# Two graph layers on one core: accumulating DMAs replaced by engine work, a reordered opening, queue orders written out, and one subtraction moved from VectorE to GpSimd

## The chip, the cores and the metric

One core of one Trainium2 chip runs the whole program. The time is the device time of one execution in microseconds (us). The engines are TensorE (PE; its weight loads are PEld), VectorE (DVE), ScalarE (ACT), GpSimd (POOL) and SyncE (SP), which here only issues DMAs. Each engine takes its instructions in order; semaphores join them.

## What is computed

The input x has 8 batches of 1,024 rows and 256 columns; adj is 1,024 x 1,024.

```python
def _L0(x, adj, weight, bias):
    deg = adj.sum(axis=1)
    deg_inv_sqrt = jnp.where(deg > 0, jax.lax.rsqrt(deg), 0.0)
    norm_adj = adj * deg_inv_sqrt[:, None] * deg_inv_sqrt[None, :]
    support = jnp.einsum('bni,io->bno', x, weight)
    return jnp.einsum('nm,bmo->bno', norm_adj, support) + bias
def _L1(x, W, a, beta, mask):
    h = jnp.einsum('bnc,cf->bnf', x, W)
    s1 = jnp.einsum('bnf,f->bn', h, a[:F_, 0]); s2 = jnp.einsum('bnf,f->bn', h, a[F_:, 0])
    e = jax.nn.leaky_relu(s1[:, :, None] + s2[:, None, :], negative_slope=0.2)
    att = jax.nn.softmax(e * mask[None, :, :], axis=2)
    return jax.nn.elu(jnp.einsum('bij,bjf->bif', att, h) + beta * h)
h = jnp.maximum(_layernorm(x), 0.0); x = x + _L0(h, adj, ...)
h = jnp.maximum(_layernorm(x), 0.0); x = x + _L1(h, ..., adj)
```

## The kernel before

Rows lie on the 128 partitions: a batch is eight row tiles t, or four pairs j, or two halves k. Every matrix product takes float16 operands split into a rounded part (hi) and a remainder (lo) and adds hi by hi, hi by lo and lo by hi, so a float32 result costs three matmuls. The steps of a batch, by the names in the code: stats_1 (VectorE), rstd_1 and norm_1 (GpSimd), relu_1 and hi_1 (ScalarE), split_1 (GpSimd, h_lo = h_f - h_hi), turn_h1 (DMA transposes from SyncE), project_0 (TensorE, by W0), hi_g0 and lo_g0, mix (TensorE, by the transposed adjacency adjT), x1_stats_2 (VectorE: residual, statistics of the second normalization), norm_2, relu_2, hi_2, split_2, turn_h2, project_1 (by W1 and the two attention vectors), hi_g1, lo_g1, keep_s, spread_s2, then for each row tile relu (ScalarE), leaky_relu and mask_max (VectorE), exp (ScalarE), add_beta (VectorE: beta times the row sum onto the diagonal), hi_p (ScalarE), lo_p (VectorE: score - p_hi), turn_p (two DMA transposes), attend (TensorE), and for each pair elu (ScalarE), elu_sums (VectorE), add_out and store.

Two places use DMAs that add to what is in memory, issued by GpSimd: add_bias adds (bias - 1) to xin (L332), add_out adds the elu result to xmid (L338). mix carries the row factor of the adjacency in x1_stats_2 (dinv_out), and its column factor in h1 (sc1 = rs1 * dinv), so norm_1 of batch 0 waits for all degrees.

Each engine's order is a hand-written list `run(b, s, q)` of steps of three neighbouring batches, guarded by live(); `iterations` calls it for s = -1 and 0, in a loop of two passes with two calls each, and for s = 5 to 8. Before it stand the steps of the opening: loads, the transposition of adj on TensorE (adjT_hi on ScalarE, adjT_lo on VectorE), weights, degrees. pT, score and adj tiles are rings of four; xin and xmid have two buffers; g0 and mix share the two banks of mix_ps, project_1 has hw_ps, attend and spread_s2 tr_ps.

Of the kernel before, what the change touches and what calls it, by code (L numbers as in the profile page):

```python
# [30 lines left out]
def two_layers(nc, x, adj, w0, bias, w1, a, beta, out):  # L31
    with ExitStack() as ctx:
# [38 lines left out]
        bias_rows = sb("bias_rows", [P, C], F32)  # L71
# [11 lines left out]
        dinv_out = sb("dinv_out", [P, NT], F32)  # L83
# [19 lines left out]
        ones = s2_rows[:, 0:P]  # L103
        w0_raw = score[:, 0, 0:CT * C].rearrange("p (k c) -> p k c", k=CT)
        w1_raw = score[:, 0, CT * C:2 * CT * C].rearrange("p (k c) -> p k c", k=CT)
        a_rows = score[:, 1, 0:2 * C].rearrange("p (i c) -> p i c", i=2)
# [9 lines left out]
        small_loaded = sem("small_loaded")  # L116
        adj_loaded = [sem(f"adj_loaded_{cut}") for cut in range(ADJ_CUTS)]
        x_loaded = [sem(f"x_loaded_{parity}") for parity in range(2)]
        out_added = [sem(f"out_added_{j}") for j in range(PAIRS)]
        out_stored = [[sem(f"out_stored_{parity}_{j}") for j in range(PAIRS)] for parity in range(2)]  # L120
        consts, bias_ready, passed = map(sem, ("consts", "bias_ready", "passed"))
        wa_dot, wa_scaled, w_hi_made, wa_hi_made, w_split = map(sem, ("wa_dot", "wa_scaled", "w_hi_made", "wa_hi_made", "w_split"))
        deg_even, deg_odd, dinv_made = map(sem, ("deg_even", "deg_odd", "dinv_made"))
# [3 lines left out]
        biased = [sem(f"biased_{k}") for k in range(NK)]  # L127
# [14 lines left out]
        elu_exp, elu_relu, elu_sum = map(sem, ("elu_exp", "elu_relu", "elu_sum"))  # L142
# [26 lines left out]

        def halves(k):  # L170
            return slice(k * TK * CT, (k + 1) * TK * CT)
# [5 lines left out]
        def iterations(eng, run):  # L177

            run(-1, -1, 0)
            run(0, 0, 0)
# [4 lines left out]
            run(6, 6, 0)  # L187
            run(7, 7, 0)
            run(8, 8, 0)

        def live(s):
            return 0 <= s < B
# [4 lines left out]
        def _(sp):  # L197
# [15 lines left out]
            def turn_h1(bb, s, q, k):  # L213
# [3 lines left out]
                sp.dma_start_transpose(h1T_hi[:, halves(k), :], hi[:].rearrange("p t c -> p (t c)")).then_inc(h1T_hi_landed[k], 16)  # L217
                wait_first(sp, h1_split, NK * bb + k + 1)
# [748 lines left out]
```

## Time and profile before

| | us |
|---|---|
| median of three runs | 555.62 (554.9 to 563.6) |
| profiled execution | 560.99 |
| its span, first to last instruction | 559.1 |
| busy: PE / DVE / ACT / POOL | 461.3 / 441.3 / 406.9 / 213.0 |
| granted TensorE clock, share | 0.947 |

Busy times are sums over instructions; on PE and DVE neighbouring instructions overlap a little, so the sum can exceed what the clock on the wall gives. The busy share of a whole span is an average over stages with different limits.

### The profile page before, as it was taken

The page shows a single profiled execution, that of the slowest core. Times are in us where ns is not written, and L with a number is a line of the kernel's source. Part 1 is how long each engine was busy: PE and PEld are TensorE (multiplying, and loading weights), DVE is VectorE, ACT ScalarE, POOL GpSimd, SP SyncE. Part 2 cuts the span into 40 slices and gives each one's busy share as a digit, 9 for nine tenths or more (in the row PEclk, how much of TensorE's full clock was granted, in tenths as well). Part 3 has the DMA queues.
Part 4 walks back from the last instruction along what each step waited for, and adds up shares of the span by engine and source line. Part 5 has one row for each costly group of instructions (what it writes and reads, how often), then busy time and mean ns, then how long its engine had stood idle before and what let it go on. Part 6 is the DMA issues. An engine that isn't in the chain of part 4 may idle for free.

```text
span 559.1 us, 11473 instructions
## 1 busy us (share of the span) xinstructions
PE 461.3 (83%) x3968; PEld 395.9 (71%) x3968; DVE 441.3 (79%) x956; ACT 406.9 (73%) x667; POOL 213.0 (38%) x235
## 2 busy tenths in 40 slices
PE   2509958979999869985899989987999899976683
PEld 2307837868888758874788778875988798865462
DVE  3933344998998859997499899886999899889871
ACT  2752354798987858787488898876879896889761
POOL 2131452346353614563244744462355423420011
PEclk9958987999999989999899999998999999998878
DMA  8573661799899998999499989999698999879886
GB/s 293 222 98 53 81 159 26 120 162 217 145 196 177 191 136 156 184 210 142 87 175 207 220 141 176 198 217 160 135 172 166 166 175 151 152 131 182 143 158 142
DMA packets 234953, 89.77 MB, mean 161 GB/s; under 512 B 204432, under 2 KB 229648, under 8 KB 234896
## 3 DMA queue, kind: packets, MB, share of 16 engines
q1 hardware_dynamic: 220864, 71.33, 67.4%
q0 software_dynamic: 13056, 16.78, 20.4%
q10 hardware_dynamic: 976, 0.92, 0.5%
q8 instruction: 34, 0.56, 0.4%
q14 instruction: 23, 0.19, 0.1%
HBM read 13.50 MB, written 8.39 MB: 39 GB/s over the span
## 4 chain that ended last, share of the span: by engine, by line
PE 30%; DVE 26%; DMA 12%; SPq 11%; ACT 8%; issue 7%; POOL 4%; POOLq 0%; DVEq 0%; ACTq 0%
PE mix_ps L596 7%; PE mix_ps L598 6%; PE mix_ps L597 6%; DVE score L819 6%; DMA h1T_lo<-h_lo 5%; SPq L236 4%; DVE score L804 4%; DVE elu_neg L843 3%; DMA out_x<-xmid 3%; DVE score L824 3%; SPq L234 3%; ACT h_f L420 2%; PE tr_ps L672 2%; DVE st L730 2%; PE tr_ps L668 2%
## 5 line engine op out<-in xcount | busy, mean ns | idle before, releaser
L596 PE MATMUL mix_ps<-g_hi,adjT_hi 128*128 128x256 f16 x512 | 139.6, 273 | 0.8 <-DVE g_lo L753 0.8
L598 PE MATMUL mix_ps<-g_hi,adjT_lo 128*128 128x256 f16 x512 | 139.6, 273 | 0.0
L597 PE MATMUL mix_ps<-g_lo,adjT_hi 128*128 128x256 f16 x512 | 139.6, 273 | 0.0
L668 PE MATMUL tr_ps<-g_hi,pT_hi 128*128 128x256 f16 x512 | 119.4, 279 | 11.0 <-DMA pT_hi<-p_hi 11.0
L669 PE MATMUL tr_ps<-g_lo,pT_hi 128*128 128x256 f16 x512 | 119.5, 279 | 0.0
L482 ACT ACTIVATE p_hi<-score 128x1024 f16<-128x1024 f32 x64 | 67.7, 1058 | 38.1 <-DVE score L832 38.1
L819 DVE SCALAR_TENSOR_TENSOR score<-tr_ps,s_col,score 128x1024 f32<-128x1024 f32 x64 | 81.4, 1272 | 0.3 <-ACT score L467 0.3
L824 DVE CUSTOM_DVE_ANT_0 score<-score,adj_rows 128x1024 f32<-128x1024 f32 x64 | 79.3, 1239 | 0.9 <-DVE score L819 0.7
L804 DVE TENSOR_TENSOR score<-score,p_hi 128x1024 f16<-128x1024 f32 x64 | 77.6, 1213 | 0.6 <-ACT p_hi L482 0.6
L472 ACT ACTIVATE score<-score,neg_max 128x1024 f32<-128x1024 f32 x64 | 73.2, 1144 | 5.6 <-DVE neg_max L827 5.6
L338 POOL DMA_DIRECT2D xmid<-elu_neg x32 | 28.9, 904 | 124.7 <-DVE elu_neg L843 124.7
L467 ACT ACTIVATE score<-s_rows,s_col 128x1024 f32<-128x1024 f32 x64 | 72.3, 1147 | 3.5 <-DMA pT_lo<-score 3.5
L672 PE MATMUL tr_ps<-g_hi,pT_lo 128*128 128x256 f16 x512 | 68.0, 277 | 3.5 <-DMA pT_lo<-score 3.3
L668 PEld LDWEIGHTS tr_ps<-g_hi,pT_hi 128*128 128x128 f16 x512 | 51.1, 100 | 19.5 <-issue 9.4
L596 PE MATMUL mix_ps<-w_hi,h1T_hi 128*128 128x256 f16 x128 | 37.6, 293 | 32.3 <-DMA h1T_lo<-h_lo 29.4
L596 PE MATMUL hw_ps<-w_hi,h2T_hi 128*128 128x259 f16 x128 | 37.7, 295 | 25.6 <-DVE s_col L814 7.7
L672 PEld LDWEIGHTS tr_ps<-g_hi,pT_lo 128*128 128x128 f16 x512 | 50.8, 100 | 11.0 <-DMA pT_lo<-score 4.3
L669 PEld LDWEIGHTS tr_ps<-g_lo,pT_hi 128*128 128x128 f16 x512 | 51.1, 100 | 6.8
L596 PEld LDWEIGHTS mix_ps<-g_hi,adjT_hi 128*128 128x128 f16 x512 | 50.1, 98 | 7.1 <-DVE g_lo L753 1.3
L597 PEld LDWEIGHTS mix_ps<-g_lo,adjT_hi 128*128 128x128 f16 x512 | 50.1, 98 | 5.8
L598 PEld LDWEIGHTS mix_ps<-g_hi,adjT_lo 128*128 128x128 f16 x512 | 50.1, 98 | 5.7
L326 POOL TENSOR_TENSOR h_lo<-h_f,h_hi 128x1024 f16<-128x1024 f32 x16 | 34.4, 2149 | 43.5 <-ACT h_hi L453 43.5
(78 smaller groups left out, 898.7 us busy)
## 6 DMA issues: line engine op xcount, KB each, us to landing
xin<-in_x SPq DMA_DIRECT2D x8, 1024.0 KB, 6.3
xin<-bias_rows POOLq DMA_DIRECT2D x16, 512.0 KB, 7.7
xmid<-elu_neg POOLq DMA_DIRECT2D x32, 256.0 KB, 4.1
out_x<-xmid SPq DMA_DIRECT2D x32, 256.0 KB, 3.9
adj_rows<-in_adj SPq DMA_DIRECT2D x4, 1024.0 KB, 14.1
pT_hi<-p_hi SPq DMA_TRANSPOSE x64, 4.1
pT_lo<-score SPq DMA_TRANSPOSE x64, 3.6
score<-in_L_gnn_weight ACTq DMA_DIRECT2D x1, 256.0 KB, 5.1
```

The source lines that it names most:

```text
L467: act.activation(score[:, t % RING], s2_rows[:], ACT.Relu, bias=s_col[:, s % 2, t, 1:2], scale=4.0).then_inc(relu_made, 1)
L472: act.activation(score[:, t % RING], score[:, t % RING], ACT.Exp, bias=neg_max[:, t:t + 1], scale=SLOPE, accum_out=row_sum[:, s % 2, t:t + ...
L482: act.activation(p_hi[:, t % 2], score[:, t % RING], ACT.Copy).then_inc(p_hi_made, 1)
L596: pe.matmul(dst, left[0], right[0], start=first, stop=False)
L597: pe.matmul(dst, left[0], right[1], start=False, stop=False)
L598: return pe.matmul(dst, left[1], right[0], start=False, stop=last)
L668: pe.matmul(dst, pT_hi[:, r, m], g1_hi[:, s % 2, m], start=m == 0, stop=False)
L669: pe.matmul(dst, pT_hi[:, r, m], g1_lo[:, s % 2, m], start=False, stop=False)
L672: mm = pe.matmul(dst, pT_lo[:, r, m], g1_hi[:, s % 2, m], start=False, stop=m == NT - 1)
L804: dve.tensor_tensor(score[:, r, 0:N // 2].bitcast(F16), score[:, r], p_hi[:, t % 2], ALU.subtract).then_inc(p_split, 1)
L819: dve.scalar_tensor_tensor(score[:, t % RING], s2_ps, s_col[:, s % 2, t, 0:1], score[:, t % RING], ALU.add, ALU.add).then_inc(leaky, 1)
L824: dve.tensor_tensor_reduce(score[:, t % RING], score[:, t % RING], adj_rows[:, t], 1.0, LOWEST, ALU.mult, ALU.max, max5[:, t:t + 1]).then_ ...
```

## The change

Both accumulating DMAs go. The bias comes into mix as one more matmul for each row tile (bias_sum by bias_parts, the rounded part and the remainder of bias - 1), and add_out becomes a GpSimd addition on 512 columns. lo_p moves from VectorE to GpSimd. In the opening the row factor is multiplied into adj before it is transposed (scale_adj, eight VectorE steps), the column factor of batch 0 into its g0, so norm_1 of batch 0 needs no degrees; inverse roots are made for each of the four cuts of adj as it lands, and transposition, projection and the first mix are interleaved row tile by row tile. Other batches keep sc1 = rs1 * dinv. The residual and the elu sum take a pair in one instruction each. hi and lo transposes are separate steps of SyncE's list. The lists of all engines are written out anew, for the opening, for the loop (still two passes of two batches, now s = 1 to 4, then 5) and for the end.

```diff
-            def add_bias(bb, s, q, k):
...
-                pool.dma_start(xin[:, s % 2, rows], bias_rows[:].unsqueeze(1).broadcast_to([P, TK, C]),
-                               accum_op=ALU.add).then_inc(biased[k], 16)
...
             def add_out(bb, s, q, j):
                 slot = 2 * (j % 2)
-                wait_first(pool, elu_sum, NT * bb + 2 * j + 2)
-                pool.dma_start(xmid[:, s % 2, 2 * j:2 * j + 2], elu_neg[:, slot:slot + 2],
-                               accum_op=ALU.add).then_inc(out_added[j], 16)
+                wait_first(pool, elu_sum, PAIRS * bb + j + 1)
+                pool.tensor_tensor(xmid[:, s % 2, 2 * j:2 * j + 2].rearrange("p t c -> p (t c)"),
+                                   xmid[:, s % 2, 2 * j:2 * j + 2].rearrange("p t c -> p (t c)"),
+                                   elu_neg[:, slot:slot + 2].rearrange("p t c -> p (t c)"), ALU.add).then_inc(out_made, 1)
+
+            def lo_p(b, s, q, t):
+                r = t % RING
+                pool.wait_ge(p_hi_made, NT * b + t + 1)
+                pool.tensor_tensor(score[:, r, 0:N // 2].bitcast(F16), score[:, r], p_hi[:, t % 2],
+                                   ALU.subtract).then_inc(p_split, 1)
...
-                pool.tensor_tensor(sc1[:, t], rs1[:, t], dinv[:, t], ALU.mult).then_inc(sc1_made, 1)
+                if s == 0:
+                    pool.tensor_copy(sc1[:, t], rs1[:, t]).then_inc(sc1_made, 1)
+                else:
+                    pool.wait_ge(dinv_made, ADJ_CUTS)
+                    pool.tensor_tensor(sc1[:, t], rs1[:, t], dinv[:, t], ALU.mult).then_inc(sc1_made, 1)
...
+            def scale_adj(b, s, q, n):
+
+                dve.wait_ge(dinv_made, n // CUT + 1)
+                if n >= RING:
+                    dve.wait_ge(adjT_tr, n - RING + 1)
+                dve.tensor_scalar(adj_scaled[:, n % RING], adj_rows[:, n], dinv[:, n:n + 1], None, ALU.mult).then_inc(adj_scaled_made, 1)
...
+                    pe.matmul(mix_ps[:, j % 2, i * C:(i + 1) * C], bias_sum[:], bias_parts[:], start=True, stop=False)
...
-                for i, t in enumerate(tiles):
-                    dve.scalar_tensor_tensor(xmid[:, s % 2, t], mix_ps[:, j % 2, i * C:(i + 1) * C], dinv_out[:, t:t + 1],
-                                             xin[:, s % 2, t], ALU.mult, ALU.add).then_inc(x1_made, 1)
+                dve.scalar_tensor_tensor(xmid[:, s % 2, 2 * j:2 * j + 2].rearrange("p t c -> p (t c)"), mix_ps[:, j % 2],
+                                         1.0 / (ADJ_SCALE * W_SCALE), xin[:, s % 2, 2 * j:2 * j + 2].rearrange("p t c -> p (t c)"),
+                                         ALU.mult, ALU.add).then_inc(x1_made, 1)
...
+                lo_p(b - 1, s - 1, q, 5)
+                add_out(b - 1, s - 1, q, 0)
+                lo_p(b - 1, s - 1, q, 6)
+                add_out(b - 1, s - 1, q, 1)
+                lo_p(b - 1, s - 1, q, 7)
+                rstd_1(b + 2, s + 2, q, 0)
+                norm_1(b + 2, s + 2, q, 0)
+                lo_p(b, s, q, 0)
+                add_out(b - 1, s - 1, q, 2)
+                split_1(b + 2, s + 2, q, 0)
+                lo_p(b, s, q, 1)
+                norm_2(b + 1, s + 1, q, 0)
+                rstd_1(b + 2, s + 2, q, 1)
+                add_out(b - 1, s - 1, q, 3)
+                lo_p(b, s, q, 2)
+                norm_1(b + 2, s + 2, q, 1)
+                split_2(b + 1, s + 1, q, 0)
+                lo_p(b, s, q, 3)
+                norm_2(b + 1, s + 1, q, 1)
+                lo_p(b, s, q, 4)
+                split_2(b + 1, s + 1, q, 1)
+                split_1(b + 2, s + 2, q, 1)
...
+                mix(b + 1, s + 1, q, 2)
+                mix(b + 1, s + 1, q, 3)
+                attend(b, s, q, 0)
+                project_0(b + 2, s + 2, q, 0)
+                project_1(b + 1, s + 1, q, 0)
+                project_1(b + 1, s + 1, q, 1)
+                attend(b, s, q, 1)
+                attend(b, s, q, 2)
```

## Rows read from the trace of the kernel before

**Rows 1.** Stretch, length, busy time (count) of each engine, PE clock, DMA share, GB/s.

```profile
0.00:49.50 49.50, 17.01 (x112) 13.60 (x112) 25.27 (x47) 22.61 (x32) 10.90 (x25) 0.83 0.71 188
49.50:94.40 44.90, 36.70 (x298) 30.50 (x298) 17.58 (x64) 17.98 (x33) 17.51 (x25) 0.89 0.45 83
...
147.80:452.10 304.30, 276.56 (x2443) 240.18 (x2442) 265.32 (x575) 244.20 (x407) 136.25 (x138) 0.98 0.98 171
```

**Rows 2.** Timeline of TensorE where batch 7's mix begins: start, duration.

```profile
452.07 0.27 PE L596 MATMUL mix_ps<-g_hi,adjT_hi 128*128 128x256 f16 x1
452.18 0.27 PE L597 MATMUL mix_ps<-g_lo,adjT_hi 128*128 128x256 f16 x1
```

**Rows 3.** Timeline of VectorE around the one gap of a turn.

```profile
386.38 0.75 DVE L843 SCALAR_TENSOR_TENSOR elu_neg<-elu_neg,elu_pos 128x256 f32<-128x256 f32 x2
391.22 0.16 DVE L814 TENSOR_SCALAR s_col<-hw_ps 128x6 f32<-128x6 f32 x1 [4.09 <-ACT g_hi L458]
```

**Rows 4.** Waits (total us, times, longest), then a DMA queue's share.

```profile
PE mix_ps L596 <- DMA h1T_lo<-h_lo: 29.4, 5, 17.1
...
DVE xmid L790 <- DMA out_x<-xmid: 4.9, 6, 1.1
...
q0 software_dynamic: 13056, 16.78, 20.4%
```

**Rows 5.** Timelines of the opening by engine, then a queue's share from 34 to 45.

```profile
7.48 1.41 DVE L730 BATCH_NORM_STATS2 st<-xin 128x6 f32<-128x256 f32 x4 [7.48 <-DMA xin<-in_x]
...
9.70 1.04 POOL L292 TENSOR_TENSOR rs<-ve,neg_half 128x4 f32<-128x4 f32 x1
...
25.40 0.25 POOL L376 TENSOR_SCALAR deg_pos<-deg 128x8 f32<-128x8 f32 x1 [12.96 <-DVE deg L743]
...
29.13 2.07 ACT L420 ACTIVATE h_f<-xin,sh,sc 128x256 f32<-128x256 f32 x4 [2.75 <-POOL sh L303]
...
36.70 4.27 SPq L217 DMA_TRANSPOSE h1T_hi<-h_hi  x1
...
42.45 0.37 PE L596 MATMUL mix_ps<-w_hi,h1T_hi 128*128 128x256 f16 x1 [17.13 <-DMA h1T_lo<-h_lo]
...
49.56 0.28 PE L596 MATMUL mix_ps<-g_hi,adjT_hi 128*128 128x256 f16 x1
...
q0 software_dynamic: 1056, 1.05, 68.2%
```

**Rows 6.** Groups by line: busy us, mean ns, idle before.

```profile
L804 DVE TENSOR_TENSOR score<-score,p_hi 128x1024 f16<-128x1024 f32 x64 | 77.6, 1213 | 0.6 <-ACT p_hi L482 0.6
...
L843 DVE SCALAR_TENSOR_TENSOR elu_neg<-elu_neg,elu_pos 128x256 f32<-128x256 f32 x64 | 41.9, 688 | 8.6 <-ACT elu_pos L498 8.4
...
L326 POOL TENSOR_TENSOR h_lo<-h_f,h_hi 128x1024 f16<-128x1024 f32 x16 | 34.4, 2149 | 43.5 <-ACT h_hi L453 43.5
...
L790 DVE SCALAR_TENSOR_TENSOR xmid<-mix_ps,dinv_out,xin 128x256 f32<-128x256 f32 x64 | 28.0, 478 | 19.7 <-PE mix_ps L598 14.3 <-DMA out_x<-xmid 4.9 <-issue 0.4
```

**Rows 7.** Timelines of VectorE and GpSimd; then by line, ns min/median/max.

```profile
350.91 2.69 DVE L843 SCALAR_TENSOR_TENSOR elu_neg<-elu_neg,elu_pos 128x256 f32<-128x256 f32 x2
...
351.06 2.26 POOL L321 TENSOR_TENSOR h_lo<-h_f,h_hi 128x1024 f16<-128x1024 f32 x1
...
L843 DVE SCALAR_TENSOR_TENSOR elu_neg<-elu_neg,elu_pos x64: 404/418/2366, 134.7 to 552.4; 128x256 f32<-128x256 f32 x64
...
L824 DVE CUSTOM_DVE_ANT_0 score<-score,adj_rows x64: 1202/1218/2573, 97.5 to 537.1; 128x1024 f32<-128x1024 f32 x64
...
L832 DVE SCALAR_TENSOR_TENSOR score<-beta_ident,row_sum,score x64: 318/341/1231, 100.4 to 540.4; 128x128 f32<-128x128 f32 x64
```

**Rows 8.** Stretch of batch 7's attend starts; then VectorE and GpSimd at the end.

```profile
514.00:548.00 34.00, 25.14 (x169) 19.15 (x170) 26.20 (x48) 23.58 (x39) 3.42 (x4) 0.81 0.94 150
...
552.44 0.43 DVE L843 SCALAR_TENSOR_TENSOR elu_neg<-elu_neg,elu_pos 128x256 f32<-128x256 f32 x1 [0.30 <-ACT elu_pos L498]
...
553.16 0.86 POOL L338 DMA_DIRECT2D xmid<-elu_neg  x1 [5.92 <-DVE elu_neg L843]
```

More of the change, by code:

```diff
@@ new lines, in _ @@
+            norm_1(2, 2, 0, 1)
+            split_2(1, 1, 0, 1)
+            lo_p(0, 0, 0, 4)
+            split_1(2, 2, 0, 1)
+            batches(pool, run)
+            lo_p(5, 5, 0, 5)
+            add_out(5, 5, 0, 0)
+            lo_p(5, 5, 0, 6)
+            add_out(5, 5, 0, 1)
+            lo_p(5, 5, 0, 7)
+            lo_p(6, 6, 0, 0)
+            norm_2(7, 7, 0, 0)
+            add_out(5, 5, 0, 2)
+            lo_p(6, 6, 0, 1)
+            split_2(7, 7, 0, 0)
+            add_out(5, 5, 0, 3)
@@ new lines, in _ @@
+            lo_p(6, 6, 0, 2)
+            lo_p(6, 6, 0, 3)
+            norm_2(7, 7, 0, 1)
+            lo_p(6, 6, 0, 4)
+            split_2(7, 7, 0, 1)
+            lo_p(6, 6, 0, 5)
+            add_out(6, 6, 0, 0)
+            lo_p(6, 6, 0, 6)
+            add_out(6, 6, 0, 1)
+            lo_p(6, 6, 0, 7)
+            lo_p(7, 7, 0, 0)
+            lo_p(7, 7, 0, 1)
+            lo_p(7, 7, 0, 2)
+            lo_p(7, 7, 0, 3)
+            add_out(6, 6, 0, 2)
+            lo_p(7, 7, 0, 4)
+            lo_p(7, 7, 0, 5)
@@ new lines, in _ @@
+            batches(act, run)
+            hi_g0(7, 7, 0, 2)
+            keep_s2(6, 6, 0)
+            hi_g0(7, 7, 0, 3)
+            relu(6, 6, 0, 0)
+            relu(6, 6, 0, 1)
+            relu(6, 6, 0, 2)
+            exp(6, 6, 0, 0)
+            hi_p(6, 6, 0, 0)
+            exp(6, 6, 0, 1)
+            relu(6, 6, 0, 3)
+            hi_p(6, 6, 0, 1)
+            elu(5, 5, 0, 2)
+            relu(6, 6, 0, 4)
+            relu_2(7, 7, 0, 0)
+            hi_2(7, 7, 0, 0)
+            elu(5, 5, 0, 3)
@@ L714, in run @@
-                if live(s + 1):
-                    project_1(b + 1, s + 1, q, 6)
-                    project_1(b + 1, s + 1, q, 7)
-            pe.wait_ge(w_split, 3)
-            pe.wait_ge(adjT_lo_made, NT)
-            for j in range(PAIRS):
-                project_0(0, 0, 0, j)
-            iterations(pe, run)
+                spread_s2(b, s, q)
+                project_0(b + 1, s + 1, q, 3)
+                attend(b - 1, s - 1, q, 5)
+                mix(b + 1, s + 1, q, 0)
+                mix(b + 1, s + 1, q, 1)
@@ new lines, in _ @@
+            project_1(1, 1, 0, 2)
+            attend(0, 0, 0, 2)
+            project_1(1, 1, 0, 3)
+            project_0(2, 2, 0, 0)
+            project_0(2, 2, 0, 1)
+            attend(0, 0, 0, 3)
+            project_1(1, 1, 0, 4)
+            project_1(1, 1, 0, 5)
+            attend(0, 0, 0, 4)
+            project_1(1, 1, 0, 6)
+            project_1(1, 1, 0, 7)
+            project_0(2, 2, 0, 2)
+            batches(pe, run)
+            spread_s2(6, 6, 0)
+            project_0(7, 7, 0, 3)
```

1237 lines of the change are left out of this document (821 added, 416 removed).

## Prediction

> **What bounds the kernel now.** I read the stages first, then the largest groups, then the waits, and last the two ends of the span line by line. The execution has four parts: an opening of 49.5 us up to the first matrix product with the adjacency (a "mix"), a first turn of the pipeline, a repeating part, and a last part from the mix of batch 7 on [rows 1]. The repeating part holds five turns in 304.30 us, 60.9 us each. In one turn VectorE is busy 265.32/5 = 53.1 us, ScalarE 48.8, GpSimd 27.3, and the DMA share is 0.98. TensorE's 2,443 matmuls start 0.11 us apart when nothing holds them [rows 2]: about 53.3 us a turn. So VectorE and TensorE are level, 7 to 8 us below the period, with the DMA engines full. VectorE runs for some 52 us of a turn without a gap and then stands 4.09 us behind ScalarE [rows 3]; that gap begins at TensorE, which waited for h1T_lo (29.4 us in five waits, 17.13 of them in the opening) [rows 4, 5]. VectorE also waits 4.9 us for stores that must leave xmid. The repeating part is thus held by VectorE's own list and by transposes that stand in line on a full DMA.
>
> **Opening.** Today all degrees come first: GpSimd starts the degree chain at 25.40, ScalarE the first relu at 29.13, then come four transposes on SyncE, and TensorE is idle from 25.3 to 42.45 [rows 5]. One of these transposes takes 4.27 us to issue, because the accumulating bias DMA holds 68.2% of the DMA engines from 34 to 45. After the change the first normalization needs no degree: rs1 stands at 10.74, so relu_1 can run from about 12, and its transposes stand behind the input loads only. What is late next is VectorE's list, which starts at 7.48 when x lands. It is busy 25.27 us up to the first mix now [rows 1]. Operations of 1,024 columns take about 1.21 (p_lo, [rows 6]). By that, four adjT remainders are left for later (-4.8), two h1 remainders go to GpSimd (-2.4), and about 2.6 of work on W1 and the attention vectors follows later; eight row scalings come in (no row shows one; between half of 1.21 and 1.21; I take 1.2, having the same 1,024 float32 columns as p_lo: +9.6), half of the statistics of batch 1 (four of the row that begins at 7.48 and their aggregation: +1.7), and the bias split (+1). The sum is 27.8, hence 35, and with some 4 us of waits for the per-cut inverse roots on GpSimd (2 to 3 us each, as the chain from 25.40 to the relu) 39. So the first mix begins near 39 instead of 49.56. From there to the second mix pass 44.9 us [rows 1]: four adjT tiles are now turned inside it, which adds some 2 us, and batch 1 is normalized and transposed before it ends, which saves about as much. Gain 11 us; bounds 4 (VectorE and GpSimd block each other here too) and 16 (no waits).
>
> **The remainders p_lo on GpSimd.** VectorE loses 64 x 1.213 = 77.6 us [rows 6]. The two merged steps take less. Between 0.418 for 256 columns (an elu sum undisturbed, [rows 7]) and 1.213 for 1,024 lie 0.68 us for 512: 32 elu sums at 0.68 instead of 64 at 0.418, and 32 x1 at 0.68 instead of 28.0 us in all, together about 11 us less. On GpSimd the same subtraction on the same shape takes 2.15 us (h_lo), so eight of them and four additions of half the size (about 1.07 each, half of h_lo) add 21.5 us a turn; it stands at 27.3 now and loses its DMA issues, four of 0.86 [rows 8] and two for the bias: some 43 of a turn, not the bound as such.
>
> But the two engines exclude each other. At 350.91 two elu sums, 0.75 us when undisturbed, take 2.69, and the h_lo that began at 351.06 ends 0.3 us before them [rows 7]. All elu sums together take 41.9 us instead of 64 x 0.418 = 26.8. The longest mask (2.573 against 1.218) and the longest add_beta (1.231 against 0.341) also lie on an h_lo. This is 15.1 + 1.4 + 0.9 = 17.4 us of VectorE over 30 h_lo (16 of L326 and 14 of L321), 0.58 us each. With 64 such operations more and 32 of half the size, VectorE gets back 64 x 0.58 + 32 x 0.29 = 46 us. No row shows p_lo itself beside VectorE's list, so the price per operation lies between 0 and 1.95 us (longest elu sum less the median); I take 0.58, from the most similar operation under the orders shown. The Trainium skill (SBUF — State Buffer, section "Who interferes with whom") says that a VectorE instruction with two SBUF inputs and a GpSimd instruction that reads SBUF exclude each other for the whole instruction and that issue order decides who blocks; the rows agree (0.418 to 2.366 us for one elu sum), and by this rule alone each new subtraction may cost up to its own 2.15 us, which would be the first rival below.
>
> VectorE's net is -77.6 - 11 + 46 = -43 us over eight batches, 5.3 a turn: 53.1 becomes 47.8. TensorE gets eight matmuls a batch for the bias, 8 x 0.11 = 0.9 us: 54.2, now the longest list.
>
> **Accumulating DMAs.** They hold 20.4% of the DMA engines' time [rows 4]. Without them the share of a turn falls from 0.98 to about 0.78, the transposes have room, and an output tile goes from its elu sum through a 1.1 us addition to the store, where 0.86 us of issue and a transfer stood. These hide behind other work in most turns; what they free is the 12.3 us of TensorE waits for h1T_lo outside the opening and the 4.9 for stores, 17.2 in all. It belongs to the idle time of a turn, so I don't add it to the next term.
>
> **The orders, and the period.** The period can't go below TensorE's 54.2. All five queues get another order, each now issues the hi and lo transposes apart, and SyncE's waits still hold back all that stands behind them, p transposes and loads included. I can't see from the old trace which wait will end last. I take half of the way from 60.9 to the floor, 57.5: 3.4 us by five turns, 17 us. Bounds: 33 (floor reached), and 14 lost (price per GpSimd operation 1.34 us, that is all of the 17.4 us on the 13 h_lo that did hit something, which makes VectorE 55.4 with the old 7.8 of idle time).
>
> **Last part.** From the first to the last attend of batch 7 pass 34 us, 4.8 a tile, with VectorE 26.2 busy [rows 8]. Afterwards the operations of one tile that exclude each other (mask, add_beta, half an elu sum, p_lo and half an addition) come to 1.22 + 0.34 + 0.34 + 2.15 + 0.55 = 4.6, so these tiles gain 2 us at most. At the very end the last elu sum finishes at 552.9, then come the accumulating DMA from 553.16 on and the last store, to 559.1; an addition of 1.1 us in place of the DMA saves about 3. With 2 more for the mixed stretch before, the term is 7 us (3 lost to 12 won).
>
> **The sum.** The profiled execution took 560.99 us (span 559.1): 561 - 11 - 17 - 7 = 526. It lies 1.0% over the median of the runs shown (555.62), so in terms of the median I forecast 526 x 0.990 = 521 us.
>
> **Rivals.** First, slower than before: GpSimd's subtractions fall on VectorE's mask, beta and elu operations nearly every time. At the full 1.95 us VectorE's turn is 53.1 - 9.7 - 1.4 + 8 x 1.95 + 4 x 0.98 = 61.5, with the old idle time 69.3, 8.4 more than now in five turns: 561 - 11 + 42 - 3 = 589, or 583 by the median. It ends slower than before from a price of about 1.4 us on, and by 2% from 1.6. For it speaks that GpSimd's reading time (8 + 4 subtractions, four additions) is half of a turn; against it, that 17 of 30 h_lo cost VectorE nothing now, since no two-input operation of VectorE came due while they ran. Chance 0.09.
>
> Second, another wait takes the place of the old one and the period stays at 60.9: GpSimd's queue has lo_p 1 and 2, add_out 3 (behind attend 7, elu and VectorE's sum) and a norm ahead of split_2, which makes h2T late, and TensorE's order now meets project_1 one attend earlier. Only the opening and the end are left: 561 - 11 - 3 = 547, 541 by the median, with 548 as likely. Chance 0.18.
>
> Third, TensorE's floor is reached: 561 - 16 - 33 - 12 = 500, 495 by the median. For it: the DMA gets 20% free and VectorE 5 us; against it, in-order queues left 7 us a turn before, and the TensorE clock was granted at 0.83 in the opening and 0.81 over the last attends. Chance 0.15.
>
> **How the numbers follow.** The forecast itself (505 to 537) has 0.58. A change of 2% is about what these runs can tell from none, so the bounds are 544.5 and 566.7. Faster: 0.58 + 0.15 + a good quarter of the second rival, 0.78. Within 2%: the rest of that rival and the cheaper half of the first, 0.15. Slower: 0.07. The range leaves out most of the slower rival and the far half of the third: 500 to 556.
>
> **What would show it.** First mix matmul at 36 to 43 us and second mix at 80 to 87: the opening. Mix to mix 56 to 59: the period; VectorE busy near 48 and GpSimd near 43 a turn, DMA share 0.75 to 0.85. Elu sums, masks and betas over their medians by some 0.6 us per GpSimd subtraction: the price. Last elu sum to end under 4 us. The prediction is wrong if masks run at 2 us or more on average, if TensorE stands before project_1 waiting for h2T, or if the first mix is not before 46.

## Result, and the profile after

The changed kernel takes 520.86 us (median of 10 runs, 518.19 to 522.14), the kernel before 559.39 in the same job. The ratio is 0.938, 95% interval 0.934 to 0.942: faster by 6%. The forecast was 521, range 500 to 556. The profiled execution took 520.39 us, with a span of 518.6. The ratio compares the fast executions alone (about 555 us before), and the profiled execution of the kernel before (560.99) is a slow one, so the parts below differ by 40.5 us in all where the runs show some 34, and in which part the surplus lies is open.

The kernel after by stages, with the cuts of [rows 1] (first mix, second, third, mix of batch 7); then two single turns (a turn runs from the first mix matmul of one batch to that of the next). Columns: stretch, length, busy time (count) of TensorE, its weight loads, VectorE, ScalarE and GpSimd, granted clock, DMA share, GB/s.

```profile
0.00:38.80 38.80, 14.95 (x97) 12.88 (x98) 26.60 (x48) 19.41 (x31) 18.22 (x41) 1.00 0.68 213
38.80:81.70 42.90, 37.26 (x323) 32.11 (x321) 24.32 (x73) 21.39 (x38) 15.50 (x20) 0.96 0.41 75
81.70:139.10 57.40, 51.35 (x450) 44.70 (x448) 46.53 (x97) 49.14 (x76) 38.85 (x32) 0.94 0.71 128
139.10:415.10 276.00, 271.94 (x2459) 241.67 (x2458) 226.06 (x492) 242.93 (x403) 202.68 (x168) 0.99 0.82 147
415.10:518.60 103.50, 82.41 (x713) 70.86 (x710) 78.85 (x133) 77.22 (x124) 65.43 (x38) 0.92 0.65 132
...
139.10:193.50 54.40, 54.40 (x499) 48.65 (x498) 45.91 (x102) 49.29 (x82) 41.61 (x35) 1.00 0.86 157
193.50:254.70 61.20, 57.14 (x499) 49.73 (x497) 46.79 (x102) 49.09 (x81) 42.68 (x38) 0.94 0.84 148
```

Read the lengths first:

| Part | before | after | difference | forecast |
|---|---|---|---|---|
| up to the second mix | 94.4 | 81.7 | -12.7 | -11 |
| first turn | 53.4 | 57.4 | +4.0 | 0 |
| five turns | 304.3 | 276.0 | -28.3 | -17 |
| last part, to the end of the span | 107.0 | 103.5 | -3.5 | -7 |

The gain is in the repeating part: 55.2 us a turn for 60.9. VectorE's busy time falls to 226.06/5 = 45.2 a turn, GpSimd's rises to 40.5, the DMA share falls from 0.98 to 0.82. In the turn from 139.10 TensorE is busy for all of its 54.40 us.

The groups of the kernel after that answer to [rows 6, 7] (busy us, mean ns | idle before):

```profile
L443 POOL TENSOR_TENSOR score<-score,p_hi 128x1024 f16<-128x1024 f32 x64 | 143.5, 2243 | 64.4 <-ACT p_hi L659 64.1
...
L1203 DVE CUSTOM_DVE_ANT_0 score<-score,adj_rows 128x1024 f32<-128x1024 f32 x64 | 99.8, 1559 | 1.0 <-DVE score L1198 0.7
L1198 DVE SCALAR_TENSOR_TENSOR score<-tr_ps,s_col,score 128x1024 f32<-128x1024 f32 x64 | 81.1, 1276 | 11.9 <-ACT score L644 11.7
L1213 DVE SCALAR_TENSOR_TENSOR score<-beta_ident,row_sum,score 128x128 f32<-128x128 f32 x64 | 40.7, 636 | 5.1 <-ACT score L649 4.9
L1224 DVE SCALAR_TENSOR_TENSOR elu_neg<-elu_neg,elu_pos 128x512 f32<-128x512 f32 x32 | 29.1, 908 | 14.8 <-ACT elu_pos L672 14.7
```

The remainder has left VectorE. Its masks (L1203), betas (L1213) and elu sums (L1224), which take 1.22, 0.35 and 0.68 us by their medians, have means of 1.56, 0.64 and 0.91: they wait for GpSimd. leaky_relu (L1198), which reads one operand from PSUM, doesn't. The extra over these medians is 21.8 + 18.5 + 7.2 = 47.5 us over 64 remainders, 32 h_lo and 32 additions; an addition counted as half, 0.42 us each.

### The profile page after: what moved, and what is told of

It reads as the page before. It is cut to its first block, busy times and chain, and to the rows that moved or that the text cites. A ratio compares the mean times of both kernels' runs of the same rounds, so it can differ in the third digit from the quotient of the medians.

```text
span 518.6 us, 11638 instructions
## 1 busy us (share of the span) xinstructions
PE 457.9 (88%) x4032; PEld 402.2 (78%) x4032; DVE 402.4 (78%) x841; ACT 410.1 (79%) x671; POOL 340.7 (66%) x296
## 4 chain that ended last, share of the span: by engine, by line
PE 74%; DVE 9%; ACT 6%; POOL 5%; issue 3%; DMA 2%; POOLq 0%; SPq 0%; ACTq 0%; DVEq 0%
PE mix_ps L894 13%; PE mix_ps L893 13%; PE mix_ps L892 13%; PE tr_ps L976 8%; PE tr_ps L975 8%; PE tr_ps L979 8%; PE hw_ps L892 3%; PE hw_ps L894 3%; PE hw_ps L893 3%; DMA adj_rows<-in_adj 2%; DVE score L1198 2%; PE tr_ps L964 2%; POOL score L443 1%; DVE elu_neg L1224 1%; DVE score L1203 1%
## 5 line engine op out<-in xcount | busy, mean ns | idle before, releaser
L443 POOL TENSOR_TENSOR score<-score,p_hi 128x1024 f16<-128x1024 f32 x64 | 143.5, 2243 | 64.4 <-ACT p_hi L659 64.1
L1203 DVE CUSTOM_DVE_ANT_0 score<-score,adj_rows 128x1024 f32<-128x1024 f32 x64 | 99.8, 1559 | 1.0 <-DVE score L1198 0.7
L1198 DVE SCALAR_TENSOR_TENSOR score<-tr_ps,s_col,score 128x1024 f32<-128x1024 f32 x64 | 81.1, 1276 | 11.9 <-ACT score L644 11.7
L436 POOL TENSOR_TENSOR xmid<-xmid,elu_neg 128x512 f32<-128x512 f32 x32 | 46.9, 1468 | 21.9 <-DVE elu_neg L1224 21.9
L424 POOL TENSOR_TENSOR h_lo<-h_f,h_hi 128x1024 f16<-128x1024 f32 x16 | 40.0, 2502 | 15.5 <-ACT h_hi L598 15.5
L892 PE MATMUL hw_ps<-w_hi,h2T_hi 128*128 128x259 f16 x128 | 36.1, 282 | 11.8 <-DMA h2T_lo<-h_lo 5.1
L1213 DVE SCALAR_TENSOR_TENSOR score<-beta_ident,row_sum,score 128x128 f32<-128x128 f32 x64 | 40.7, 636 | 5.1 <-ACT score L649 4.9
```

The lines of the kernel that those rows point to most:

```text
L443: pool.tensor_tensor(score[:, r, 0:N // 2].bitcast(F16), score[:, r], p_hi[:, t % 2], ALU.subtract).then_inc(p_split, 1)
L892: pe.matmul(dst, left[0], right[0], start=first, stop=False)
L1198: dve.scalar_tensor_tensor(score[:, t % RING], s2_ps, s_col[:, s % 2, t, 0:1], score[:, t % RING], ALU.add, ALU.add).then_inc(leaky, 1)
L1203: dve.tensor_tensor_reduce(score[:, t % RING], score[:, t % RING], adj_rows[:, t], 1.0, LOWEST, ALU.mult, ALU.max, max5[:, t:t + 1]).then_ ...
```

## Experiments

The ratio is to the kernel before, measured beside each; rows are best compared by it. "Turn" is the mean of the four turns from the mix of batch 3 to that of batch 7, in the one profiled execution of each; they hold one jump of the loop, where the kernel has a loop.

| Kernel | us | ratio (95%) | turn, us |
|---|---|---|---|
| before | 559.4 | 1 | 60.3 |
| after | 520.9 | 0.938 (0.934 to 0.942) | 55.4 |
| lo_p_on_vector | 560.0 | 1.011 (1.003 to 1.020) | 60.6 |
| add_out_by_dma | 572.7 | 1.035 (1.026 to 1.043) | 62.0 |
| dma_stores_later | 610.2 | 1.103 (1.092 to 1.114) | 69.5 |
| degrees_first | 526.3 | 0.949 (0.942 to 0.957) | 55.3 |
| lo_g1_early | 519.4 | 0.938 (0.932 to 0.944) | 55.4 |
| no_bias_matmul | 524.4 | 0.944 (0.938 to 0.950) | 54.8 |
| half_lo_p | 517.5 | 0.933 (0.927 to 0.939) | 54.8 |
| before_lo_p_on_pool | 576.9 | 1.034 (1.025 to 1.042) | 61.2 |
| before_no_accum | 540.8 | 0.973 (0.968 to 0.979) | 58.6 |
| both_alone | 545.9 | 0.987 (0.978 to 0.995) | 59.6 |
| unrolled | 515.8 | 0.933 (0.928 to 0.939) | 53.7 |
| combined | 519.6 | 0.940 (0.934 to 0.946) | 53.7 |

### The remainders back on VectorE

```diff
 # VectorE, 64 times, where p_hi is ready; the calls on GpSimd are gone
+                dve.wait_ge(p_hi_made, NT * b + t + 1)
+                dve.tensor_tensor(score[:, r, 0:N // 2].bitcast(F16), score[:, r], p_hi[:, t % 2],
+                                   ALU.subtract).then_inc(p_split, 1)
```

> The changed kernel with the 64 remainders of the attention weights back on VectorE, each at the place of VectorE's list where its rounded weights are ready; orders, GpSimd additions and the bias by matmul stay. Theory: the loop of the changed kernel stands at TensorE's floor because VectorE got some 8 us a turn back (45.2 us busy of 55.2). With the remainders it carries 53 to 54 again, so the period goes to 57 to 59 and the whole to 533 to 541 (0.955 to 0.97 of the kernel before). Rival A, the transfers' relief or the new orders alone made the gain: at most 525 (0.945). Rival B, the subtraction on GpSimd costs VectorE as much as it saves: 521 or less.

Measured 560 us: the whole gain is gone, more than the theory said, and neither rival came. Of the 38 us between the two profiles 26 lie in the five turns, 5 in the first turn and 7 in the last part. The four turns in this kernel, and below them the same turns of the kernel after:

```profile
204.20:446.40 242.20, 222.78 (x1962) 192.83 (x1960) 210.14 (x427) 193.02 (x321) 103.80 (x103) 0.98 0.73 134
```

```profile
193.50:415.10 221.60, 217.54 (x1963) 193.02 (x1961) 180.15 (x391) 193.63 (x321) 161.06 (x134) 0.98 0.81 144
```

VectorE is busy 52.5 us a turn and the period is 60.6, although no accumulating DMA is left and the share is only 0.73. So rival A is out: the relief of the DMA engines and the new orders don't make the gain without VectorE's. Rival B is out too. TensorE now waits for VectorE's g_lo, 20.2 us in all for 4.9 in the kernel after:

```profile
PE hw_ps L854 <- DVE g_lo L1156: 20.2, 7, 6.1
```

One set of places for the remainders in VectorE's list was tried; a list written for them was not. The same comparison prices the block per remainder, free of other changes:

```profile
L1171 DVE CUSTOM_DVE_ANT_0 score<-score,adj_rows 128x1024 f32<-128x1024 f32 x64 | 84.4, 1319 | 0.9 <-DVE score L1166 0.7
L1166 DVE SCALAR_TENSOR_TENSOR score<-tr_ps,s_col,score 128x1024 f32<-128x1024 f32 x64 | 81.0, 1274 | 4.3 <-ACT score L606 4.3
L1181 DVE SCALAR_TENSOR_TENSOR score<-beta_ident,row_sum,score 128x128 f32<-128x128 f32 x64 | 32.3, 506 | 17.8 <-ACT score L611 17.8
L1192 DVE SCALAR_TENSOR_TENSOR elu_neg<-elu_neg,elu_pos 128x512 f32<-128x512 f32 x32 | 22.5, 703 | 9.0 <-ACT elu_pos L634 9.0
```

Masks, betas and elu sums take 139.2 us here and 169.6 in the kernel after: 30.4/64 = 0.475 us for each remainder on GpSimd. leaky_relu is the same in both (1.274 and 1.276).

### The additions as accumulating DMAs again

```diff
-                pool.tensor_tensor(xmid[:, s % 2, 2 * j:2 * j + 2].rearrange("p t c -> p (t c)"),
-                                   xmid[:, s % 2, 2 * j:2 * j + 2].rearrange("p t c -> p (t c)"),
-                                   elu_neg[:, slot:slot + 2].rearrange("p t c -> p (t c)"), ALU.add).then_inc(out_made, 1)
+                pool.dma_start(xmid[:, s % 2, 2 * j:2 * j + 2], elu_neg[:, slot:slot + 2],
+                               accum_op=ALU.add).then_inc(out_added[j], 16)
```

> The changed kernel with the 32 additions of add_out as accumulating DMAs again; all else stays. Theory: in the loop nobody waits for add_out, so the period stays at 54 to 55; the last pair's chain grows by some 2.9 us (4.1 us to landing for 1.26): 521 to 527 (0.937 to 0.948). Rival, the DMA share is what held the loop before (0.98 with both sorts of accumulating DMA, 0.82 with none): the period grows by 2 us or more, 535 and above.

Measured 572.7, slower than the kernel before. The time lies 46 us over the upper end of my theory. The rival's number came, but not by the DMA engines' share, which is 0.80 in these turns and 0.81 in the kernel after. The four turns, SyncE's waits, then SyncE's timeline with the operation of ScalarE that follows:

```profile
203.20:451.20 248.00, 225.35 (x1962) 195.69 (x1960) 194.32 (x386) 194.18 (x321) 154.60 (x129) 0.96 0.80 145
...
SPq L215 <- DMA xmid<-elu_neg: 40.1, 9, 7.2
SPq L167 <- DMA xmid<-elu_neg: 36.2, 8, 6.2
...
325.10 0.38 SPq L215 DMA_DIRECT2D out_x<-xmid  x1
325.67 4.28 SPq L250 DMA_TRANSPOSE pT_lo<-score  x2
...
331.00 1.15 ACT L644 ACTIVATE score<-s_rows,s_col 128x1024 f32<-128x1024 f32 x1 [2.63 <-DMA pT_lo<-score]
```

SyncE stands 76 us at stores until an accumulating DMA has landed (4.1 us by its median; the addition takes 1.26). The changed order puts two stores ahead of transposes of remainders; these issue late, the score buffer comes free late, and ScalarE stands. VectorE's betas also rise from 0.64 to 1.02 us: 32 of 64 take over 0.65 us instead of 15, with as many subtractions on GpSimd, and VectorE is busy 48.6 us a turn for 45.0. So there are two candidates for the 6.6 us a turn, SyncE's stand and VectorE's longer operations.

To test the queue, the next kernel moves the stores back (stores 2 and 3 of a batch go to the end of the turn's list):

```diff
-                store(b - 1, s - 1, q, 0)
...
                 turn_p_lo(b - 1, s - 1, q, 7)
-                store(b - 1, s - 1, q, 1)
+                store(b - 1, s - 1, q, 0)
...
                 turn_h1_hi(b + 2, s + 2, q, 0)
+                store(b - 1, s - 1, q, 1)
```

> The kernel with accumulating DMAs for add_out in the changed order (1.035), in which the stores of the output stand one to six places later in SyncE's list, behind transposes that stood behind them. Theory: SyncE waited at the stores for the accumulating DMA to land (40 us by the waits) and the transposes of the attention weights queued behind that; moved back, the turns fall from 62.0 to 55 to 58 us: 527 to 548 (0.945 to 0.98). Rival, the descriptor writing on GpSimd and the transfers themselves hold VectorE and the queues: turns of 60 or more, 560 and above (1.005).

Measured 610.2, far over the theory; the rival's number came. Two rows of its waits:

```profile
DVE xmid L1177 <- DMA out_x<-xmid: 75.4, 15, 9.1
...
SPq L215 <- DMA xmid<-elu_neg: 11.4, 5, 3.3
```

SyncE's wait at the store nearly went, as the theory has it, but the stores now left so late that VectorE waited 75.4 us for xmid to come free, and TensorE 11 us a turn behind it. So what is shown is where SyncE stood and that this wait moves with the store's place; that it alone costs the 6.6 us a turn is not shown, and what the issuing on GpSimd costs, the rival's mechanism, was not separated. A place between the two was not tried.

### One part alone in the kernel before

```diff
 # before_lo_p_on_pool: p_lo leaves VectorE's list and enters GpSimd's
 # before_no_accum: add_bias is gone, and
-                pool.dma_start(xmid[:, s % 2, 2 * j:2 * j + 2], elu_neg[:, slot:slot + 2],
-                               accum_op=ALU.add).then_inc(out_added[j], 16)
+                pool.tensor_tensor(xmid[:, s % 2, 2 * j:2 * j + 2].rearrange("p t c -> p (t c)"),
+                                   xmid[:, s % 2, 2 * j:2 * j + 2].rearrange("p t c -> p (t c)"),
+                                   elu_neg[:, slot:slot + 2].rearrange("p t c -> p (t c)"), ALU.add).then_inc(out_added[j], 1)
 # both_alone: both edits
```

> The kernel before with one part of the change alone: the 64 remainders of the attention weights run on GpSimd. The accumulating DMAs, the opening and the orders stay as before. Theory: the loop gets the 8 us a turn of VectorE back and its period falls by 2 to 5 us, opening and end stay: 530 to 550 (0.95 to 0.985). Rival A, this move alone carries the loop's whole gain (28 us): 530 or less. Rival B, GpSimd's subtractions block VectorE by as much as they take off it: 556 or more.

> The kernel before without its accumulating DMAs alone: add_out is an addition on GpSimd, and the bias is left out altogether (neither the DMA nor the matmul). Remainders, opening and orders stay. Theory: VectorE still carries 53 us a turn and waits for the rest, so the loop gains little; first mixes come earlier by what waited for the bias: 547 to 555 (0.98 to 0.993). Rival A, the share of the DMA engines held the loop: 540 or less. Rival B, GpSimd's additions block VectorE: 560 or more.

> The kernel before with both moves and none of the orders: no accumulating DMA (add_out as GpSimd's addition, the bias left out altogether) and the 64 remainders on GpSimd; opening, loop order and end as before. Alone, the first made 0.973 (four turns from the third mix on at 58.6 us each) and the second 1.034 (61.2). Theory A, the two together free VectorE and the DMA engines, and that is the loop's gain: turns of 54 to 56, 522 to 531 (0.937 to 0.953). Theory B, GpSimd's subtractions need the lists of GpSimd, SyncE and VectorE that were written for them: turns of 57.5 or more, 537 or above (0.964).

Alone, the remainders on GpSimd made the kernel 3.4% slower, against my theory: rival B's number, but not its mechanism, since VectorE is freed. Without the accumulating DMAs alone it was 2.7% faster, more than the theory said and at the edge of rival A; both together gained 1.3%, as theory B had it. Four turns of each, in this order:

```profile
216.70:461.60 244.90, 217.73 (x1955) 190.88 (x1954) 188.15 (x424) 195.20 (x326) 166.56 (x142) 0.99 0.96 167
```

```profile
199.90:434.10 234.20, 218.24 (x1955) 191.19 (x1953) 212.16 (x458) 195.49 (x326) 109.13 (x103) 0.99 0.74 140
```

```profile
206.30:444.80 238.50, 221.91 (x1954) 193.48 (x1952) 189.52 (x424) 195.14 (x326) 164.08 (x134) 0.97 0.72 138
```

In the first and third VectorE is as free as the forecast wanted (47.0 and 47.4 us a turn), and the period is 61.2 and 59.6. So VectorE's time is needed and not enough. TensorE waits for h1T_lo, 29.4 us before [rows 4], in the three kernels in the same order:

```profile
PE mix_ps L622 <- DMA h1T_lo<-h_lo: 43.4, 10, 16.9
...
PE mix_ps L583 <- DMA h1T_lo<-h_lo: 3.0, 6, 0.9
...
PE mix_ps L609 <- DMA h1T_lo<-h_lo: 13.2, 8, 2.8
```

With the remainders on GpSimd the wait grows by 10 to 14 us, with the accumulating DMAs or without: GpSimd's h_lo now stand in line with remainders, and their transposes come late. That is the kind of wait that the second rival named, though for h1T and not h2T. Without the accumulating DMAs the wait nearly goes. In the kernel before it makes the long turns: 63.3, 66.0 and 61.4 us, where the two without it take 56.8. The longest of them, which also holds the loop's jump, and the next one; TensorE's wait in it; and the transposition that it waits for, from issue to landing, beside two accumulating DMAs:

```profile
211.10:277.10 66.00, 56.65 (x490) 48.53 (x489) 53.54 (x118) 48.13 (x82) 29.69 (x31) 0.95 0.95 161
277.10:333.90 56.80, 54.03 (x490) 47.54 (x489) 53.00 (x117) 49.48 (x83) 26.34 (x27) 1.00 1.03 186
...
265.92 0.39 PE L596 MATMUL mix_ps<-w_hi,h1T_hi 128*128 128x256 f16 x1 [5.24 <-DMA h1T_lo<-h_lo]
...
h1T_lo<-h_lo SPq DMA_TRANSPOSE x1, 7.7
```

In the three long turns this transposition takes 5.5, 7.7 and 5.6 us, in the short ones 3.1, and in before_no_accum 3.1 to 3.9. So in the old order the accumulating DMAs cost the loop by late transpositions, 12.3 us over the five turns (304.3 against 292.0). Between both_alone and the kernel after lie the orders, the merged steps on VectorE and the bias by matmul: 4.2 us a turn.

### What holds the loop now

```diff
 # half_lo_p: GpSimd subtracts columns 0 to 511, the transpose moves half, the matmuls use that half twice
-                pool.tensor_tensor(score[:, r, 0:N // 2].bitcast(F16), score[:, r], p_hi[:, t % 2],
+                pool.tensor_tensor(score[:, r, 0:N // 4].bitcast(F16), score[:, r, 0:N // 2], p_hi[:, t % 2, 0:N // 2],
 # no_bias_matmul
-                    pe.matmul(mix_ps[:, j % 2, i * C:(i + 1) * C], bias_sum[:], bias_parts[:], start=True, stop=False)
 # unrolled
-            with eng.Fori(0, 2) as q:
-                run(q * 2 + 1, 1, q)
-                run(q * 2 + 2, 2, q)
-            run(5, 5, 0)
+            for turn in range(1, 6):
+                run(turn, turn, 0)
```

> The changed kernel with half of each remainder: GpSimd subtracts 512 of the 1024 columns, the transposing DMA of the remainders moves half, and the matmuls take the first half of the remainders in place of the second. Some 34 us of GpSimd's work and about half of what it blocks VectorE by goes. Theory: the loop stands at TensorE's floor, so only the first turn and the last part gain: 515 to 521 (0.927 to 0.938). Rival, what GpSimd takes from VectorE still sets the period: 512 or less.

> The changed kernel without the matmul that adds the bias: the bias is left out of the sum altogether. Theory: TensorE bounds four of five turns of the changed loop, and 64 matmuls at some 0.11 us each come off it: 514 to 519 (0.925 to 0.934). Rival, another engine's chain sets the period: no change, 520 to 522.

> The changed kernel with the loop of two times two turns written out as four turns: no branch, the same instructions in the same order. In the changed kernel all engines stand for 2 to 4 us around 243 to 251, where the loop jumps back, and this turn takes 61.2 us against 54.4. Theory: the jump's refill of instructions costs this; without it the turn takes 54 to 56 and the whole 514 to 517 (0.92 to 0.926). Rival, the instructions of a longer program have to be fetched as well and the stall comes at several places: 520 or more.

half_lo_p came as the theory has it, at 517.5. Its masks, betas and elu sums take 19.3 us less in all, and the turn only 0.6, all of it in the turn with the jump (58.9 us); the others stay at 54.3. So what GpSimd takes from VectorE doesn't set the turn.

no_bias_matmul came out against the theory: 524.4, no faster, and over the rival's range too. One of its turns, and a wait of TensorE in another:

```profile
137.60:192.20 54.60, 53.68 (x490) 47.53 (x488) 47.77 (x102) 49.03 (x82) 42.32 (x34) 1.00 0.85 152
...
281.72 0.27 PE L892 MATMUL hw_ps<-w_hi,h2T_hi 128*128 128x259 f16 x1 [1.38 <-issue]
```

TensorE has 0.7 us less work here than in the first undisturbed turn of the kernel after, and the turn is no shorter: it now stands ahead of project_1, 0.8 to 1.4 us in each of four turns. At the place shown, the transposition to h2T_lo, issued at 278.38, landed 3.2 us later, 0.1 us ahead of the matmul. So besides TensorE's list a second chain, the one to h2T, is about as long.

unrolled came as its theory has it and is, by the median, the fastest kernel of the study: 515.8 us (514.8 to 517.3, against 518.2 to 522.1 for the kernel after). By the ratios the intervals of the two overlap, so the traces have to show it. In the kernel after, TensorE and ScalarE stand where the loop jumps back without a wait that the profile names, VectorE stands behind ScalarE, and the clock falls (rows of TensorE, ScalarE and VectorE, a stretch of 4 us, and the transfers of instructions between 240 and 252); below them a turn of unrolled at the same place:

```profile
245.51 1.45 PE L964 MATMUL tr_ps<-ident,s_col 128*128 128x128 f32 x8 [2.49 <-issue]
...
247.01 0.60 ACT L612 ACTIVATE g_hi<-mix_ps 128x512 f16<-128x512 f32 x1 [3.85 <-issue]
...
250.97 1.15 ACT L644 ACTIVATE score<-s_rows,s_col 128x1024 f32<-128x1024 f32 x1 [2.44 <-issue]
...
247.64 0.69 DVE L1166 SCALAR_TENSOR_TENSOR g_lo<-mix_ps,g_hi 128x512 f16<-128x512 f32 x1 [4.00 <-ACT g_hi L612]
...
248.00:252.00 4.00, 2.43 (x13) 1.68 (x12) 2.09 (x10) 1.56 (x2) 1.41 (x3) 0.50 0.79 172
...
q8 instruction: 3, 0.05, 1.6%
```

```profile
195.50:249.90 54.40, 54.40 (x498) 48.51 (x497) 45.71 (x101) 49.04 (x81) 41.43 (x35) 1.00 0.87 154
```

All turns after the first are 54.4 us there (the last 51.8), TensorE without a gap: the jump cost 61.2 - 54.4 = 6.8 us. So its rival, stalls at several places, is out. That the engines stand for instructions fits the q8 row, three 16 KB transfers in 9 us where in the loop they otherwise come 11 to 16 us apart; that these end the stands is not shown. In degrees_first, lo_g1_early and half_lo_p, which keep the loop, the turn with the jump takes 58.9 to 60.8 us, the three others before the last 54.3 to 54.6.

### The opening and the last part

```diff
 # degrees_first, GpSimd (and relu_1, hi_1 on ScalarE likewise): batch 0's norm behind the degrees
+            inverse_root(0, 0, 0, 2)
+            inverse_root(0, 0, 0, 3)
             norm_1(0, 0, 0, 0)
             norm_1(0, 0, 0, 1)
 # lo_g1_early, VectorE
+            lo_g1(7, 7, 0, 7)
             leaky_relu(7, 7, 0, 0)
...
             leaky_relu(7, 7, 0, 5)
-            lo_g1(7, 7, 0, 7)
 # combined: lo_g1_early, unrolled, and on GpSimd
             lo_p(0, 0, 0, 0)
+            split_2(1, 1, 0, 0)
             lo_p(0, 0, 0, 1)
-            split_2(1, 1, 0, 0)
```

> The changed kernel, in whose opening alone batch 0's norm and relu of the first layer stand behind all four cuts of the degrees again, on GpSimd (norm_1, split_1 behind the inverse roots) and on ScalarE (relu_1, hi_1 behind the degree sums). Theory: this interleaving is what brought the first mix from 49.6 to 38.8; without it the first mix starts at 45 to 49, and the whole takes 527 to 531 (0.948 to 0.957). Rival, VectorE's list of rows of the adjacency matrix sets the first mix anyway: first mix at 39 to 42, 521 to 525.

> The changed kernel with one instruction of VectorE's list moved: lo_g1(7, 7) of tile 7 stands ahead of leaky_relu(7, 0) instead of behind leaky_relu(7, 5). TensorE stands from 478.4 to 487.9 in the changed kernel, until this instruction has run. Theory: attend of batch 7 then starts by about 479 to 480, but the last tiles are spaced by VectorE's and ScalarE's work, so the end moves by 0 to 3 us only: 518 to 521 (0.932 to 0.938). Rival, the stand of 9.2 us is on the path that sets the end: 512 to 514 (0.92 to 0.925).

> The changed kernel with the loop written out, lo_g1(7, 7) of tile 7 early, and in the opening batch 1's split_2 ahead of the second remainder on GpSimd and its two transposes ahead of that remainder's on SyncE. Theory: the first turn loses its wait of 5 us for the transposed remainders in part (2 us), besides what the loop written out brings (5 us) and 0 to 1.5 us at the end: 510 to 516 (0.913 to 0.924). Rival, the second tile's remainder comes late instead: as the loop written out alone.

degrees_first has its first mix at 43.7 (38.8 after, 49.6 before) and takes 526.3, between the two forecasts and nearer to the theory. before_no_accum has its first mix at 45.6. So early normalization is worth 4.9 and the leaving bias DMA 4.0 of the 10.8 us, if they add up. The second figure is uncertain: both_alone, with the same opening as before_no_accum, has its first mix at 48.8.

lo_g1_early takes 519.4 us (519.0 to 521.2), the same, as its theory has it. TensorE's stand is broken into shorter ones, and the end doesn't move. The kernel after:

```profile
487.86 0.37 PE L975 MATMUL tr_ps<-g_hi,pT_hi 128*128 128x256 f16 x1 [9.22 <-issue]
```

and here:

```profile
484.88 0.37 PE L975 MATMUL tr_ps<-g_hi,pT_hi 128*128 128x256 f16 x1 [3.92 <-DMA pT_hi<-p_hi]
492.48 0.40 PE L975 MATMUL tr_ps<-g_hi,pT_hi 128*128 128x256 f16 x1 [3.19 <-ACT elu_pos L672]
```

combined takes 519.6 us, over its forecast and no better than unrolled. Its edit of the first turn gained nothing: the turn takes 59.8 us, 57.5 in unrolled. The wait that it was made for fell from 5.1 to 2.7 us, and the next one came late in its place:

```profile
105.93 0.27 PE L890 MATMUL hw_ps<-w_hi,h2T_hi 128*128 128x259 f16 x1 [2.70 <-DMA h2T_lo<-h_lo]
...
118.98 0.38 PE L890 MATMUL hw_ps<-w_hi,h2T_hi 128*128 128x259 f16 x1 [6.30 <-DVE g_lo L1186]
```

## Why the prediction was right or wrong

The time was hit, and partly by luck. The sum for the profiled execution was 526; it took 520.4. The factor 0.990 took the missing 5 us off again, but the profiled execution of the kernel after lies at its median. The parts are off in both directions, by up to 11 us, and partly cancel.

- *Opening, -11: measured -12.7.* First mix at 38.8 for 39 forecast, its end at 62.4, second mix at 81.7 inside 80 to 87. VectorE is busy 26.60 us up to the first mix, 27.8 were worked out. The eight row scalings took 7.8 us for the 9.6 set down: 0.72 to 0.77 each, but 2.59 for the one that began together with an h_lo on GpSimd at 22.1. Both named causes count, by degrees_first and before_no_accum.
- *First turn: not in the sum, measured +4.0.* I priced five turns and left this one as it was. TensorE stands 5.1 us for the remainders of batch 1's second normalization. Their subtraction stood behind two p_lo on GpSimd and was blocked itself (3.11 for 2.13), and SyncE had a pair of p_lo's transposes ahead (GpSimd, SyncE, then TensorE's wait):

```profile
97.86 4.27 POOL L443 TENSOR_TENSOR score<-score,p_hi 128x1024 f16<-128x1024 f32 x2
102.09 3.11 POOL L431 TENSOR_TENSOR h_lo<-h_f,h_hi 128x1024 f16<-128x1024 f32 x1
...
100.02 3.37 SPq L249 DMA_TRANSPOSE pT_lo<-score  x2
...
105.28 1.23 SPq L237 DMA_TRANSPOSE h2T_lo<-h_lo  x1
...
PE hw_ps L892 <- DMA h2T_lo<-h_lo: 5.1, 1, 5.1
```

  This is the second rival, h2T late behind lo_p, in one turn of six, and one of the three things that I had named as signs of being wrong.
- *Period, -17: measured -28.3.* The step that failed is "half of the way from 60.9 to the floor". The turns reached the floor, 54.3 to 54.4 for the 54.2 worked out (the last 51.8), except the one with the jump, 61.2; that is the third rival's loop. The idle time that I put down to in-order queues and expected to stay in half went. In the kernel before it wasn't spread over the turns: two took 56.8 us, and three 61.4 to 66.0 with late h1T_lo. The turn with the jump is the longest there too, 66.0 for a mean of 59.6 in the other four; that accounts for at most 1.3 of the 6.7 us between 60.9 and the floor.
- *Price per GpSimd operation, 0.58: measured 0.42 to 0.475.* The 0.58 itself was read too low: the 41.9 us of the elu sums count overlapping pairs once, and against 32 pairs at 0.75 the extra was 17.9 and the price 0.67. The term was +46 us; measured are 47.5 in all less some 20 before. VectorE's turn is 45.2 for 47.8 forecast. The first rival needed 1.4. (The lower bound of the period, 14 lost, comes to 12 by its own figures, 55.4 + 7.8 - 60.9 in five turns; nothing rests on it.) The Trainium skill (SBUF — State Buffer, section "Who interferes with whom") says that a VectorE instruction with two SBUF inputs meets GpSimd's reads, and one with at most one SBUF input, outside the modes that use both ports, does not; masks, betas and elu sums grew and leaky_relu with one PSUM input didn't, as it says.
- *Accumulating DMAs: "hide behind other work in most turns", no term of their own.* Wrong in both orders. In the old one, before_no_accum gained 12.3 us in the five turns, and TensorE's wait for h1T_lo outside the opening, the 12.3 us that I had named and given no term, fell to 3.0; part of the gain may be that the profiled execution before lay 5 us over its median. There their price is late transpositions. In the new order, put back for the additions alone, they cost 6.6 us a turn at an unchanged share of the DMA engines; SyncE stands behind them at the stores, and VectorE's operations are longer, and which of the two makes the 6.6 is open.
- *Last part, -7: measured -3.5.* From the last elu sum's end to the end of the span it is 4.0 us for "under 4" (6.2 before): 2.2 won for the 3 forecast. The addition took 1.26, not 1.07. The rest of the term, 4 us on the tiles, shrank to 1.3: masks of over 2 us and a beta of 2.21 stand there. That TensorE's 9.22 us stand behind lo_g1 caused it is ruled out by lo_g1_early.

```profile
513.93 0.69 DVE L1224 SCALAR_TENSOR_TENSOR elu_neg<-elu_neg,elu_pos 128x512 f32<-128x512 f32 x1 [2.33 <-ACT elu_pos L672]
...
514.70 1.26 POOL L436 TENSOR_TENSOR xmid<-xmid,elu_neg 128x512 f32<-128x512 f32 x1 [1.76 <-DVE elu_neg L1224]
```

The larger lesson is one that the hit hides. I added the parts as if each were worth its own time. In the loop none is: each undone alone in the kernel after gives back the whole gain of the loop or more. Of the two moves alone in the kernel before, one was slower and the other made a third of the loop's gain (1.7 of 4.9 us a turn in the last four turns; 12.3 of 28.3 us over all five). The second rival, at 0.18, is close to what the remainders do without their orders: the period stays. The orders without the two moves were not run, so what they are worth alone stays open.

## What to carry to other kernels

Price a move between engines together with the places that it takes in the in-order queues. Here the same move was worth 39 us in one set of orders and cost 19 in another (5 there when the accumulating DMAs were gone too). For every store or trigger that changes its source, name what stands behind it on its issuing queue: 2.8 us more until the data landed came with 6.6 us more a turn. Where a turn sits on its longest list, look for the turn that doesn't: the one with the loop's jump was 6.8 us longer, and writing the loop out gave the fastest kernel.

## What the runs showed of the hardware that was not expected

- The jump back of the loop is dear on TensorE and ScalarE. The queues jump at different times (SyncE at 224.6, GpSimd 228.9, VectorE 235.4, TensorE 241.0, ScalarE 242.0). The trace's record of the branch lasts 4.25 us on TensorE and 45 to 68 ns on the other four; where the loop ends and TensorE doesn't jump, 83 ns. GpSimd and VectorE go on there without a gap; ScalarE stands 3.85 us, and VectorE's 4.0 us later on are a wait for ScalarE. In the kernel before TensorE's branch takes 4.63 us. TensorE's granted clock fell to 0.50, its lower level, at 246.1, after TensorE had stood 2.5 us until 245.5, and rose at 252.9. The turn was 61.2 us for 54.4. The Trainium skill (Advanced Engine Details and Errata, section "Control Flow Timing") gives a compare-and-branch, which this is in the trace, as about 108 ns; on four engines it is shorter here, on TensorE 40 times as long.
- How often GpSimd blocks VectorE depends on when they meet, not only on the number of operations: with the same 64 remainders and the same lists for both, 15 betas of 64 took over 0.65 us in the kernel after and 32 in add_out_by_dma.
- The opening's granted clock rose from 0.83 [rows 1] to 1.00 with the new order and was 0.84, a mean of stretches at either level, in degrees_first. Once TensorE had begun, its longest stand ahead of the first mix was 17.1 us before, 5.4 after and 8.8 in degrees_first, whose row is

```profile
0.00:43.70 43.70, 16.30 (x97) 14.25 (x98) 23.52 (x49) 19.52 (x31) 18.21 (x41) 0.84 0.59 189
```
